# Eight neighbouring tokens per partition, slots ahead of the shared block, wider dummies, and table adds behind the dense product

## The edit

Token 1024 b + 8 p + m now stands on partition p of tile 8 b + m: eight neighbouring tokens lie on one partition, so that a transfer of several tiles has longer contiguous pieces (x, the tables of angles, table 0, the loaded sums, the output). The zeros that are written to the tables come from a tile of five rows instead of one row read repeatedly, in smaller and more transfers. The scores go out in two transfers, one per sequence. TensorE transposes the slots ahead of the first shared block. The dummies are 256 columns wide, multiply zeros, and stand once ahead of a group. VectorE adds the sum of tables 0 and 1 only behind the last dense tile. GpSimd splits the biases later.

```diff
-KEEP_WARM = {"gate": 3, "x": (1, 2, 2, 2), "logits": (2, 2, 1, 1)}
+KEEP_WARM = {"gate": 5, "x": (0, 2, 2, 2), "logits": (2, 2, 1, 1)}
...
-    x_d = X.rearrange("b s d -> (b s) d").rearrange("(n p) d -> p n d", p=P)
-    out_d = out.rearrange("b s d -> (b s) d").rearrange("(n p) d -> p n d", p=P)
-    rows_d = rows.rearrange("(n p) c -> p n c", p=P)
+    x_d = X.rearrange("b (p m) d -> p b m d", p=P)
+    out_d = out.rearrange("b (p m) d -> p b m d", p=P)
+    rows_d = rows.rearrange("(b p m) c -> p b m c", p=P, m=SEQ_TILES)
...
-                ("wo", 0)] + [("q", t) for t in range(9, NT)] + [("kv", 0), ("shared", 0), ("slots", 0)]
-    pool_order = [("rstd", 0), ("bias", 0), ("rstd", 1), ("rstd", 2), ("rstd", 3), ("norm", 3), ("lo", 0, 0), ("lo", 0, 1), ("w", 0),
+                ("wo", 0)] + [("q", t) for t in range(9, NT)] + [("kv", 0), ("slots", 0), ("shared", 0)]
+    pool_order = [("rstd", 0), ("rstd", 1), ("rstd", 2), ("rstd", 3), ("norm", 3), ("bias", 0), ("lo", 0, 0), ("lo", 0, 1), ("w", 0),
...
-        zeros = sb("zeros", [P, D])
+        zeros = sb("zeros", [P, ZROWS, D])
...
-                          sums_d[c, PART * P * n:PART * P * (n + 1), :].rearrange("(n p) d -> p n d", p=P)).then_inc(sum_in[c][n], 16)
+                          held(sums_d[c, 0:T, :].rearrange("(b p m) d -> p b m d", p=P, m=SEQ_TILES), PART * n, PART)).then_inc(sum_in[c][n], 16)
...
-                sp.dma_start(sums_z[:, share * n:share * n + share, :],
-                             zeros[:, None, :].to_broadcast([P, share, D])).then_inc(zero_out, 16)
+                for h in range(share // ZROWS):
+                    at = share * n + ZROWS * h
+                    sp.dma_start(sums_z[:, at:at + ZROWS, :], zeros[:, :, :]).then_inc(zero_out, 16)
...
-                    act.dma_start(rows_d[:, :, D:ROW], scores[:, :, :]).then_inc(scores_out, 16)
+                    for b in range(2):
+                        act.dma_start(rows_d[:, b, :, D:ROW], scores[:, SEQ_TILES * b:SEQ_TILES * b + SEQ_TILES, :]).then_inc(scores_out, 16)
...
-                    pe.matmul(bank[:, 0:P], ident[:, :], ident[:, :], start=True, stop=True)
-
+                    pe.matmul(bank[:, 0:D], ident[:, :], zeros[:, 0, :], start=True, stop=True)
+
+            pe.wait_ge(zeros_ok, 1)
             pe.wait_ge(gate_in, 16)
...
+                    if g == 0:
+                        keep_warm(ps[:, B_A, :], KEEP_WARM["gate"])
                     for kd in range(KD):
...
-                            if kd == 0:
-                                keep_warm(ps[:, bank_of[xc], P * j:P * j + P], KEEP_WARM["gate"] if g == 0 and j == 0 else KEEP_WARM["x"][g])
+                            if kd == 0 and j == 0:
+                                keep_warm(ps[:, bank_of[xc], :], KEEP_WARM["x"][g])
...
-            dve.memset(zeros[:, :], 0.0).then_inc(zeros_ok, 1)
+            dve.memset(zeros[:, :, :], 0.0).then_inc(zeros_ok, 1)
...
-                if t > SEQ_TILES:
-                    add_first(t - SEQ_TILES - 1)
             add_dense(NT - 1)
-            add_first(NT // PART - 1)
+            for n in range(NT // PART):
+                add_first(n)
```

More of the change, by code:

```diff
@@ L57 @@
 ZEROS = 5
+ZROWS = 5
 QKV = 3 * D
@@ L108, in build, with held @@
           cos_t, sin_t, out, rows, sums):
-    x_d = X.rearrange("b s d -> (b s) d").rearrange("(n p) d -> p n d", p=P)
-    out_d = out.rearrange("b s d -> (b s) d").rearrange("(n p) d -> p n d", p=P)
-    rows_d = rows.rearrange("(n p) c -> p n c", p=P)
+    x_d = X.rearrange("b (p m) d -> p b m d", p=P)
+    out_d = out.rearrange("b (p m) d -> p b m d", p=P)
+    rows_d = rows.rearrange("(b p m) c -> p b m c", p=P, m=SEQ_TILES)
+    def held(d, n, k):
+        m = n % SEQ_TILES
+        return d[:, n // SEQ_TILES, m:m + k, :]
     act_order = [("bias", 0), ("gate", 0), ("norm", 0), ("stage", 0), ("norm", 1), ("stage", 1), ("norm", 2), ("hi", 0), ("stage", 2),
@@ L394, in _ @@
             for g in range(NG):
-                sp.dma_start(x[:, TG * g:TG * g + TG, :], x_d[:, TG * g:TG * g + TG, :]).then_inc(x_in[g], 16)
+                sp.dma_start(x[:, TG * g:TG * g + TG, :], held(x_d, TG * g, TG)).then_inc(x_in[g], 16)
             sp.dma_start(w_raw[:, 0:6, :], W_in.rearrange("(n p) d -> p n d", p=P)).then_inc(win_in, 16)
@@ L400, in _ @@
             sp.dma_start(w_raw[:, 10, :], sh_up[0:P, :]).then_inc(sh_in, 16)
-            sp.dma_start(cos[:, :, :], cos_t.rearrange("(n p) d -> p n d", p=P)).then_inc(table_in, 16)
-            sp.dma_start(sin[:, :, :], sin_t.rearrange("(n p) d -> p n d", p=P)).then_inc(table_in, 16)
+            sp.dma_start(cos[:, :, :], cos_t.rearrange("(p m) d -> p m d", p=P)).then_inc(table_in, 16)
+            sp.dma_start(sin[:, :, :], sin_t.rearrange("(p m) d -> p m d", p=P)).then_inc(table_in, 16)
             sp.dma_start(sd_raw[:, :, :], sh_down.rearrange("(n p) i -> p n i", p=P)).then_inc(sd_in, 16)
@@ L419, in _ @@
                 sp.wait_ge(xn_ok[g], TG)
-                sp.dma_start(rows_d[:, t4, 0:D], xn[:, t4, :]).then_inc(xn_out[g], 16)
-                sp.dma_start(sums_d[0, 0:T, :].rearrange("(n p) d -> p n d", p=P)[:, t4, :], xn[:, t4, :]).then_inc(table_out[g], 16)
+                sp.dma_start(held(rows_d, TG * g, TG)[:, :, 0:D], xn[:, t4, :]).then_inc(xn_out[g], 16)
+                sp.dma_start(held(sums_d[0, 0:T, :].rearrange("(b p m) d -> p b m d", p=P, m=SEQ_TILES), TG * g, TG), xn[:, t4, :]).then_inc(table_out[g], 16)
             sp.wait_ge(zeros_ok, 1)
@@ L463, in _ @@
             done(pool.memset(less_t[:, :], -float(T)))
-            done(pool.iota(kconst_i[:, :], pattern=[[-P, NT]], base=T, channel_multiplier=-1))
+            done(pool.iota(kconst_i[:, :].rearrange("p (b m) -> p b m", b=2), pattern=[[-T // 2, 2], [-1, SEQ_TILES]], base=T,
+                           channel_multiplier=-SEQ_TILES))
             done(pool.iota(cpart_i[0:P // 2, :], pattern=[[0, 1]], base=0, channel_multiplier=1))
@@ L538, in _ @@
                     pool.wait_ge(bias_hi_ok, 1)
-                    pool.wait_ge(rstd_ok, 1)
+                    pool.wait_ge(xn_ok[NG - 1], TG)
                     pool.tensor_tensor(bias_hl[32:33, :], bias[32:33, :], bias_hl[32:33, :].bitcast(F32),
@@ L550, in _ @@
                 pool.wait_ge(xn_out[g], 16)
-            pool.wait_ge(scores_out, 16)
+            pool.wait_ge(scores_out, 32)
             for i in range(AHEAD):
                 gather(i)
-            pool.wait_ge(zero_out, 16 * ZEROS)
+            pool.wait_ge(zero_out, 16 * ((2 * SUMROWS - T) // P // ZROWS))
             for g in range(NG):
@@ L734, in _ @@
                 act.wait_ge(total_ok, n + 1)
-                act.dma_start(out_d[:, PART * n:PART * n + PART, :], x[:, PART * n:PART * n + PART, :]).then_inc(out_done, 16)
+                act.dma_start(held(out_d, PART * n, PART), x[:, PART * n:PART * n + PART, :]).then_inc(out_done, 16)
             act.wait_ge(out_done, 16 * NT // PART)
```

## What the kernel has to compute

```python
xn = layernorm(X)
# linear attention
Q, K, V = split(xn @ W_in.T + b_in)
Q, K = rope(Q), rope(K)                       # first 128 features, by position in the sequence
A = sum_over_tokens(K / norm(K) * V)          # one row per sequence
attn = (A * Q) @ W_out.T + b_out + xn
# mixture of 64 experts, each token takes 6, each expert at most 64 tokens
scores = softmax(xn @ gate_w.T)
routed = sum over chosen e: scores[e] * (silu(xn @ g_e) * (xn @ u_e)) @ down_e   # first 64 tokens of e, in order
shared = (silu(xn @ sh_gate.T) * (xn @ sh_up.T)) @ sh_down.T
out = X + attn + routed + shared
```

## Baseline

| what | value |
|---|---|
| time, median of 3 (lowest to highest) | 235.78 us (233.58 to 236.16) |
| profiled execution: its time, its span | 233.9 us, 232.1 us |
| 13 to 36 us: PE busy, granted clock | 21.17 us, 1.00 |
| 203 to 219 us: PE busy, granted clock | 7.66 us, 0.79 |
| 219 to 232.1 us: PE, DVE busy | 0, 10.10 us |
| PE, DVE, POOL busy, share of the span | 82%, 68%, 57% |
| DMA: packets, MB, mean GB/s | 51741, 55.20, 238 |

### Profiler output for the unedited kernel

How to read it: one execution, slowest core, us unless ns; L and a number is a source line. 1 busy time by engine, 2 the same in 40 slices (tenths; PEclk the granted TensorE clock), 3 DMA queues, 4 the chain that set the end, 5 groups by cost and what they waited for, 6 DMA issues and landing times.

```text
span 232.1 us, 4076 instructions
## 1 busy us (share of the span) xinstructions
PE 190.7 (82%) x1241; PEld 139.5 (60%) x1241; DVE 158.1 (68%) x456; ACT 97.1 (42%) x287; POOL 133.4 (57%) x125
## 2 busy tenths in 40 slices
PE   7899989498649999999999999999999868907500
PEld 7699879397426555555565665666656557807400
DVE  5976657997231845473654745998864867798995
ACT  2557488373313744453535344533653523301000
POOL 2579079862274487867777778768745520990000
PEclk9999999979977999999999999999999999976955
DMA  5999999998045799989998999999998599673596
GB/s 186 335 292 378 375 351 347 344 291 198 1 121 173 167 230 233 248 217 226 216 249 201 240 214 272 238 236 229 259 253 231 83 272 336 186 237 124 175 336 216
DMA packets 51741, 55.20 MB, mean 238 GB/s; under 512 B 5700, under 2 KB 50694, under 8 KB 51720
## 3 DMA queue, kind: packets, MB, share of 16 engines
q1 hardware_dynamic: 39152, 40.77, 56.7%
q0 software_dynamic: 6144, 9.44, 22.1%
q10 hardware_dynamic: 6424, 4.73, 6.5%
HBM read 37.36 MB, written 17.56 MB: 237 GB/s over the span
## 4 chain that ended last, share of the span: by engine, by line
PE 51%; DVE 20%; issue 11%; ACT 7%; DMA 6%; POOL 2%; DVEq 1%; ACTq 0%; POOLq 0%
PE ps L749 14%; PE ps L937 7%; PE ps L784 6%; PE ps L926 5%; PE ps L971 4%; PE ps L902 4%; PE ps L881 3%; DVE gx L1067 3%; DVE cand L1065 3%; PE ps L794 3%; PE ps L856 3%; ACT ksq L591 3%; DMA token_rows<-scores 2%; DMA gx<-in_L_attn_b_out_dram 2%; DVE x L1247 2%
## 5 line engine op out<-in xcount | busy, mean ns | idle before, releaser
L566 POOL DMA_INDIRECT expert_sums<-eo,to_row x32 | 51.5, 1611 | 38.9 <-ACT eo L691 26.3
L937 PE MATMUL ps<-gu,gxT 128*64 128x192 f32 x256 | 29.2, 351 | 0.5 <-ACT gxT L669 0.5
L545 POOL DMA_INDIRECT gx<-token_rows,from_row x16 | 16.5, 1032 | 13.5 <-DVEq L1083 8.9
L749 PE MATMUL ps<-wT_hi,xT_hi 128*128 128x256 f32 (+1 forms) x64 | 22.3, 348 | 0.0
L749 PE MATMUL ps<-wT_lo,xT_hi 128*128 128x256 f32 (+1 forms) x64 | 22.1, 345 | 0.0
L749 PE MATMUL ps<-wT_hi,xT_lo 128*128 128x256 f32 (+1 forms) x64 | 21.9, 343 | 0.0
L971 PE MATMUL ps<-dn,hidT 96*64 96x256 f32 x128 | 20.8, 404 | 1.0 <-ACT hidT L702 1.0
L937 PEld LDWEIGHTS ps<-gu,gxT 128*64 128x64 f32 x256 | 16.1, 141 | 7.8 <-issue 5.4
L1124 DVE TENSOR_TENSOR rot_k<-ps,cos 128x128 f32<-128x128 f32 x16 | 4.6, 291 | 23.6 <-ACT ksq L591 23.2
L691 ACT ACTIVATE eo<-ps 128x256 f32<-128x256 f32 x32 | 12.2, 381 | 20.2 <-PE ps L971 20.2
L749 PE MATMUL ps<-bias_hl,ones 128*128 128x256 f32 (+1 forms) x32 | 14.0, 438 | 7.4 <-ACT q L582 4.3
(11 more groups left out here) (181 smaller groups left out, 528.1 us busy)
## 6 DMA issues: line engine op xcount, KB each, us to landing
gu<-_L_ffn_gate_up_proj_dram SPq DMA_DIRECT2D x64, 192.0 KB
expert_sums<-zeros SPq DMA_DIRECT2D x5, 1280.0 KB, 12.6
dn<-in_L_ffn_down_proj_dram SPq DMA_DIRECT2D x32, 192.0 KB, 3.7
x<-in_L_attn_X_dram SPq DMA_DIRECT2D x4, 512.0 KB, 5.9
token_rows<-q SPq DMA_DIRECT2D x4, 512.0 KB, 7.0
expert_sums<-q SPq DMA_DIRECT2D x4, 512.0 KB, 7.4
xT_hi<-expert_sums SPq DMA_DIRECT2D x8, 256.0 KB, 5.7
xT_lo<-expert_sums SPq DMA_DIRECT2D x8, 256.0 KB, 5.0
```

Of the source, the lines that this page charges most:

```text
L545: pool.indirect_dma_start(gx_row[i % GX], None, rows[:, :], bass.IndirectOffsetOnAxis(ap=from_row[:, i:i + 1], axis=0)).then_inc(gx_in[i % ...
L566: pool.indirect_dma_start(sums[:, :], bass.IndirectOffsetOnAxis(ap=to_row[:, i:i + 1], axis=0), eo[:, i % 4, :], None, compute_op=ALU.add) ...
L749: mm = pe.matmul(o, a, b, start=(m == 0), stop=(m == len(mms) - 1))
L937: mm = pe.matmul(ps[CAP * e:CAP * e + CAP, B_H, 0:2 * I], gxT[:, i % 2, kd, CAP * e:CAP * e + CAP], gu[:, i % NW, e, kd, :], start=(kd == ...
```

## Expected

A chain of stages with different limits, TensorE pacing the head: 2 us there, 3.8 in the middle and 4 in the tail make 9.8 us off 235.78, so 226 us, range 221 to 231.

## Measured

Change in run time: -5.0%.

The changed kernel takes 223.47 us (222.04 to 225.36, 10 runs) against 237.29 us (233.58 to 241.62, 10 runs) of the kernel before in the same sessions: a ratio of 0.9504, 95% interval 0.9447 to 0.956. Run once more beside the experiments, on their chip, it took 222.39 us (221.49 to 225.12) against 237.96 us, a ratio of 0.940 (0.9294 to 0.9506). The profiled execution took 222.22 us with a span of 220.4 us, 11.7 us under the span of before.

The account below looks back on a forecast made before the run.

Parts of the forecast that it names:

- The dummies: Head, TensorE: half the dummy columns ahead of groups 1 to 3 save about 1 us per group; 2 us counted.
- a loss ahead of group 0: Head: the five wider dummies ahead of group 0 may hold its transposes by up to 1 us.
- way to lose: Head: with half the dummy columns the clock falls, TensorE's 21 us take up to twice as long; about 240 us.
- The slots: Middle: slots transposed before the shared block, some 4.1 us earlier, while that block fills the first gather's wait; 3.8 us counted.
- The table adds: Tail: VectorE's first table adds moved behind dense, so dense no longer waits for the long one; net 4 us saved.
- The long add's 6.4 us: Tail: VectorE's first table add takes 7.12 us instead of 0.67 and holds dense; 6.4 us return.
- 5.4 us of eight adds: Tail: eight adds of 0.67 us that partly overlapped dense now follow it, a cost set against the gain.
- The longer pieces in the transfers: First 50 us: longer pieces ease the transfers; counted as nothing.
- just in time: Middle: the rows with the scores land at 57.82 us, early enough for the gathers once the slots come first.

## Looking back

### Why the prediction was right, and where it was not

Forecast were 226 us, from 221 to 231; measured 223.47 us. The main cause is that three holds on TensorE's path went, each by its own part of the change: the wait of the gathers for the slots, with the slow clock behind it, the wait of dense for one long add on VectorE, and the dummies ahead of the transposes. Undone one at a time on the same chip, against 222.39 us for the whole change: with the slots behind the shared block 228.47 us, with VectorE's first table adds back inside dense 227.51 us, with the old dummies 225.81 us, and with the old layout of tokens and transfers 225.04 us. The differences (6.1, 5.1, 3.4 and 2.7 us) add up to 17.3 us where the whole change gave 15.6 us on that chip (237.96 to 222.39). Against 223.47 us, the median of ten in the other sessions, each is 1.1 us less, so the medians rank the large parts but leave the small ones open. The parts also lean on each other.

- **The dummies, forecast 2 us** for half the columns ahead of groups 1 to 3, less a loss ahead of group 0. Right: the search that follows the head began 2.30 us earlier, and with the old dummies put back it began 2.67 us later. The prediction's way to lose was a fall of the clock in the head. It did not fall: it was granted at 1.00 throughout the first 34.3 us. (Its price was not worked out: twice TensorE's 21 us would have made up to 247 us, and 240 us was named.)
- **The slots, forecast 3.8 us** for transposing them ahead of the shared block. The mechanism was right and the term too small. TensorE began its first pair 2.94 us earlier than the head alone gives, less than the 4.1 us of the shared block, because the queries and the first key and value tile now hold the slots from 54.24 to 56.04 us, in good part since ScalarE issues two transfers of scores (1.31 us) where it issued one (0.40 us), ahead of copies that TensorE waits for. But another 1.91 us were not in the sum. The shared block, moved into the wait for the gather, keeps TensorE busy, and the clock stayed at 1.00; before, a wait of 3.95 us was followed by 10 us at 0.66, and with the slots put back behind the block by 9.7 us at 0.50, that is at 1.2 GHz, in which the same product took 1.55 us instead of 0.87. The Trainium skill, in "TensorE: Matmul & The Clock Gate", section "What's actually happening", describes this: a gate passes half or all of the pulses, by how busy TensorE has lately been. The traces agree, with 1.00 behind the filled wait and 0.50 behind the empty one. The gain is not certain in each execution: with the adds put back inside dense, which leaves this stage as it is, a wait of 1.52 us for the third pair's rows came before a fall, and the first pairs took 9.50 us instead of the 7.60 of the changed kernel.
- **The table adds, forecast 4 us net** for moving them behind dense. The wait was read rightly, and the net is near the 4.67 us measured, but partly by luck. The long add's 6.4 us less the 5.4 us of eight adds make 1.0, and the prediction has no row for the overlap that would make it 4. Measured, dense became 8.7 us shorter (26.6 to 17.9), as the seven later adds had stood inside it too and TensorE had run at a clock of 0.81 behind its wait of 6.73 us; and the adds now end 4.8 us behind dense where they ended 0.8 us behind. An add of 512 columns with both inputs in SBUF took 7.12 us on VectorE while GpSimd added in SBUF, and 0.68 us at the same place when GpSimd was made to wait for VectorE between its adds. The Trainium skill, in "SBUF — State Buffer", section "Who interferes with whom", says that an instruction of VectorE with two SBUF inputs contends with one of GpSimd that reads SBUF, and that one with at most one SBUF input, outside VectorE's two-port modes, does not. The traces agree: VectorE's adds from PSUM took 0.43 us in the midst of GpSimd's, and 0.42 us before them.
- **The longer pieces in the transfers, counted as nothing.** This step failed. With the old layout alone put back, the chain waited 7.77 us for the two transfers of the scores, with the queues still at 318 GB/s between 50 and 54 us where they had fallen to 139 in the changed kernel; with the new layout and the slots last, where these transfers stand in the chain too, it was 3.47 us. TensorE's first rows came 1.76 us later than in the changed kernel, and the clock behind them was 0.65. The prediction looked at where the scores landed before, 57.82 us, and called that just in time; but moving the slots ahead made the scores the next thing to wait for, and with the short queue they landed early enough. So the 2.7 us are no further summand: part of what the slots gained hangs on the layout.

By the two profiles the change gave 11.7 us where the sum had 9.8: the clock behind the wait was left out (1.91 us), the term of the table adds was 0.7 us too small, that of the dummies 0.3, and the gain of the order of work alone was some 0.9 us too large. That the errors partly cancel is luck. The medians of ten are 13.8 us apart, and where the other 2 us lie no profile shows.

### What to carry to other kernels

When a wait is to be filled, look at the clock of TensorE behind it as well: work that must be done anyway and needs nothing new, moved into the wait, can pay twice, here 2.94 us and 1.91 us. Adds on VectorE with two SBUF inputs belong where GpSimd is not adding in SBUF; if they stand in the loop that feeds TensorE, one of them can hold it for all of GpSimd's queue. When one of two inputs of a gather is moved earlier, check what the other now ends on, here a transfer behind a queue that the layout of the transfers made longer or shorter. And a transfer that is split in two takes its issuing engine longer, which matters when that engine's next step is on the path.

### What the runs showed of the hardware

VectorE's add was not let in between two of GpSimd's adds. GpSimd's eight adds follow each other, 10.4 us in all in the kernel before; VectorE's add, issued at 202.26 us in the kernel before and at 197.38 us with the adds put back inside, waited until they were through, 6.6 and 6.7 us later, five adds of 1.3 us, and ended about half a microsecond after the last, both times (at 209.38 after 208.82, at 204.68 after 204.12). VectorE's search, which has one SBUF input of 1024 columns, kept its 1.23 us beside GpSimd's work.

With the new layout the full queues also moved more bytes: from 38 to 42 us 415 GB/s in the changed kernel, against 342 GB/s with the old layout alone put back and 341 GB/s in the kernel before, all at a full share of the transfer engines (1.03, 1.05 and 1.04). That it is the length of the pieces, and not which transfers were under way, is not shown apart.
